# Direct gather indices in the layer-0 edge scores, one-matmul one-head scores, and a segment softmax on 112 or 128 partitions with one bf16 penalty array

**Trace summary.** The page is one execution under the profiler, slowest core; times in us unless marked ns, Lnnn a source line. Parts: engine busy times, 40 slices in busy tenths (PEclk is TensorE's granted clock), DMA queues, the critical chain, the costliest instruction groups (busy, mean ns, idle before and its releaser), DMA issues. The chain is left out here.

```text
span 3994.6 us, 54666 instructions
## 1 busy us (share of the span) xinstructions
PE 2391.8 (60%) x11914; PEld 1588.6 (40%) x11915; DVE 2088.8 (52%) x3995; ACT 1207.7 (30%) x3537; POOL 1806.0 (45%) x1851
## 2 busy tenths in 40 slices
PE   0735555555069954992767188987604366664394
PEld 0422222222035552551456167776404244444242
DVE  5544444444748753336157567778604455556222
ACT  0322111122068910221200166665300355550010
POOL 1465555555035502113045677775471566660213
PEclk9855556555579976996876589998855677776555
DMA  3127777776168824881189678886785444440244
GB/s 125 52 55 196 192 192 193 192 190 178 36 210 220 223 63 143 277 267 53 57 329 396 212 234 246 253 258 191 193 214 158 124 131 127 128 119 4 71 150 134
DMA packets 443166, 677.83 MB, mean 170 GB/s; under 512 B 53053, under 2 KB 319843, under 8 KB 442100
## 3 DMA queue, kind: packets, MB, share of 16 engines
q1 hardware_dynamic: 308160, 342.19, 28.6%
q0 software_dynamic: 87248, 263.43, 23.7%
q10 hardware_dynamic: 47604, 70.36, 4.9%
HBM read 499.47 MB, written 178.14 MB: 170 GB/s over the span
## 5 line engine op out<-in xcount | busy, mean ns | idle before, releaser
L1357 POOL DMA_INDIRECT xn<-table,src_col x572 | 615.7, 1076 | 246.6 <-issue 157.4
L1398 PE MATMUL sum_h_ps<-xn,sum_h_hot 128*128 128x261 f32 (+1 forms) x1936 | 561.5, 442 | 226.2 <-issue 119.9
L844 POOL DMA_INDIRECT arena_b<-table,score_idx x440 | 419.6, 954 | 328.1 <-ACT score_idx L875 176.2
L1398 PEld LDWEIGHTS sum_h_ps<-xn,sum_h_hot 128*128 128x128 f32 x1936 | 405.5, 218 | 374.6 <-issue 199.1
L998 POOL DMA_INDIRECT arena_a<-table,src_col x264 | 278.5, 1055 | 328.8 <-issue 263.8
L1421 DVE TENSOR_TENSOR arena_a<-arena_a,sum_h_ps 128x522 f32 (+1 forms) x440 | 246.4, 560 | 299.0 <-issue 106.9
L928 DVE TENSOR_TENSOR xn<-xn,score_ps_hd 128x512 f32<-128x512 f32 x220 | 150.7, 685 | 371.4 <-remote 319.0
L862 PE MATMUL score_ps_en<-score_enc_rows,score_attr 30*128 30x256 bf16 x440 | 126.7, 386 | 334.4 <-DVE xn L931 279.6
L866 PE MATMUL score_ps_hd<-arena_a,score_hot 128*128 x1320 | 310.0, 403 | 0.0
L887 ACT ACTIVATE xn<-score_ps_en 128x512 f32<-128x512 f32 x220 | 131.1, 597 | 583.6 <-remote 309.5
L1096 PE MATMUL score_h_ps<-score_h_src_terms,score_h_hot 128*128 128x100 bf16 (+1 forms) x2640 | 182.7, 217 | 194.2 <-issue 135.0
(11 more groups left out here) (457 smaller groups left out, 4533.1 us busy)
## 6 DMA issues: line engine op xcount, KB each, us to landing
edge_h<-arena_b SPq DMA_DIRECT2D x110, 528.0 KB
sum_rows<-edge_h SPq DMA_DIRECT2D x220, 264.0 KB, 3.2
arena_b<-kept SPq DMA_DIRECT2D x66, 516.0 KB
kept<-arena_a ACTq DMA_DIRECT2D x56, 516.0 KB
xn_t<-edge_rows SPq DMA_DIRECT2D x110, 256.0 KB, 4.6
score_h_hot<-hots SPq DMA_DIRECT2D x220, 128.0 KB
xn<-kept SPq DMA_DIRECT2D x66, 257.0 KB
arena_a<-in_f_w SPq DMA_DIRECT2D x16, 1024.0 KB, 8.9
```

The lines of the kernel that those rows point to most:

```text
L844: pool.indirect_dma_start(rows[:, q, k, :], None, K.table0[:, :], bass.IndirectOffsetOnAxis(ap=idx[:, q, k:k + 1], axis=0)).then_inc(s_gat ...
L1357: pool.indirect_dma_start(rows[w][:, s, 0:RW], None, table, bass.IndirectOffsetOnAxis(ap=K.src_col[:, w * SUB + s:w * SUB + s + 1], axis=0 ...
L1398: ins = pe.matmul(ps[:, u, b, 0:part], lhsT=hot[:, w % QH, s, :], rhs=rows[w][:, s, b * part:(b + 1) * part], start=(s == 0), stop=(s == S ...
```

**Starting point.**

| | before |
|---|---|
| median of 3 runs | 4002.72 us |
| profiled execution | 3996.16 us |
| its span | 3994.6 us |
| PE, DVE, ACT, POOL busy | 60%, 52%, 30%, 45% |
| granted TensorE clock, mean over the span | 0.727 |
| DMA, mean over the span | 170 GB/s |

**Reference program.**

```python
# layer 0, 8 heads of 32
h = (x @ W.T).reshape(n, H, D)
h_src, h_dst = h[src], h[dst]
alpha = einsum('ehd,hd->eh', h_src, a_src) + einsum('ehd,hd->eh', h_dst, a_dst)
enc = relu(edge_attr @ edge_W.T + edge_b).reshape(-1, H, D)
alpha = alpha + sum(enc * h_dst, axis=-1)
alpha = where(alpha >= 0, alpha, 0.2 * alpha)
ex = exp(alpha - segment_max(alpha, dst)[dst])
attn = ex / maximum(segment_sum(ex, dst)[dst], 1e-10)
out = segment_sum(h_src * attn[..., None], dst) + bias
# layer 1, twice: 4 heads of 128, then 1 head of 256, each edge set with self loops
e = leaky_relu(a_src[src] + a_dst[dst], 0.2)
e = exp(e - segment_max(e, dst)[dst]); alpha = e / segment_sum(e, dst)[dst]
out = segment_sum(h[src] * alpha[:, :, None], dst) + bias
```

**Modification.**

- Layer-0 scores: the gather reads its indices straight from the array of all source indices; the index copies go. Slots grow from five to six. ScalarE copies the gathered source terms into an array, two groups late, and VectorE adds that array once at the end. The destination term becomes a 33rd column of every head (times a column of ones), so the product and the reduction take 264 columns instead of 256 and the separate small addition goes. The attribute loads move from ScalarE's queue to SyncE's; the loops of GpSimd, ScalarE and SyncE are written out.
- Softmax: 440 columns are padded to 448 and cut into 16, 32 or 112 chunks instead of 11, 22 or 110, so the three softmaxes take 128, 128 and 112 partitions (88, 88 and 110 before) with 3584, 1792 and 512 elements (5120, 2560 and 512).
- Penalties: two fp32 arrays become one bf16 array, read at two offsets, and it is loaded in the score stage ahead.
- One-head scores: the three bf16 parts lie side by side in one matmul of 75 columns instead of three accumulated ones of 25, and VectorE's mask and reduction take all parts.

```diff
-C0, C1, C2 = 11, 22, 110
+WSP = 448
+C0, C1, C2 = 16, 32, 112
...
+            def keep(g):
+                q = g % QR
+                sp.wait_ge(s_gath[q], gathered[q] + 16 * GS * (g // QR + 1))
+                sp.dma_start(K.edge_h0[g * GS * P:(g + 1) * GS * P, :].rearrange("(k p) r -> p k r", p=P),
                              rows[:, q, :, 0:ROW0]).then_inc(s_kept[q], 16)
...
+            for g in range(groups):
+                keep(g)
+                if g + Q < groups:
+                    load(g + Q)
...
             pool.wait_ge(s_rest, NT // U)
-            with aligned(pool, 0, turns) as i:
-                for q in range(Q):
-                    pool.wait_ge(s_idx, i * Q + q + 1)
-                    pool.wait_ge(s_kept[q], 16 * (i + 1))
-                    pool.nop(nofuse=True)
-                    for k in range(GS):
-                        pool.indirect_dma_start(rows[:, q, k, :], None, K.table0[:, :],
-                                                bass.IndirectOffsetOnAxis(ap=idx[:, q, k:k + 1], axis=0)).then_inc(s_gath[q], 16)
+            for g in range(groups):
+                q = g % QR
+                if g >= QR:
+                    pool.wait_ge(s_copied, g - QR + 1)
+                    pool.wait_ge(s_kept[q], 16 * (g // QR))
+                for k in range(GS):
+                    pool.indirect_dma_start(rows[:, q, k, :], None, K.table0[:, :],
+                                            bass.IndirectOffsetOnAxis(ap=K.src_col[:, g * GS + k:g * GS + k + 1], axis=0)).then_inc(s_gath[q], 16)
...
-                        pe.wait_ge(s_al, w + G * Q - 1)
+                        pe.wait_ge(s_prod, w + 1)
...
+            def sources(g):
+                q = g % QR
+                act.wait_ge(s_gath[q], gathered[q] + 16 * GS * (g // QR + 1))
+                act.activation(al2[:, g * GS:(g + 1) * GS, :], rows[:, q, :, ROW0:ROW0 + H], ACT.Copy).then_inc(s_copied, 1)
...
-                                  ps_hd[:, m, :, 0:D], ALU.mult).then_inc(s_prod, 1)
-                dve.wait_ge(s_gath[q], gathered[q] + 16 * GS * (i + 1))
-                dve.tensor_tensor(al2[:, bass.ds(w * SUB, SUB), :], ps_hd[:, m, :, D:D + H],
-                                  rows[:, q, m * SUB:(m + 1) * SUB, ROW0:ROW0 + H], ALU.add).then_inc(s_al, 1)
+                                  ps_hd[:, m, :, 0:ROW0], ALU.mult).then_inc(s_prod, 1)
                 dve.wait_ge(s_prod, w + 1 + U2)
-                dve.tensor_reduce(al[:, bass.ds(w * SUB, SUB), :], prod[:, m, :].rearrange("p (s h d) -> p s h d", s=SUB, d=DH0),
+                dve.tensor_reduce(al[:, bass.ds(w * SUB, SUB), :], prod[:, m, :].rearrange("p (s h r) -> p s h r", s=SUB, h=H),
...
+                            if H == 1:
+                                at_k = ps[:, q % Q, k * cols:(k + 1) * cols].rearrange("p (c t) -> p c t", t=TN)
+                                pe.matmul(at_k[:, :, 0:NT], lhsT=hot[:, q, m, 1, s * P:(s + 1) * P],
+                                          rhs=src_terms[:, :, 0, :], start=True, stop=True)
+                                ins = pe.matmul(at_k[:, :, NT], lhsT=hot[:, q, m, 0, s * P:(s + 1) * P],
+                                                rhs=near[:, g * G + m, 0, :], start=True, stop=True)
+                                continue
...
-            for pen, rows in ((pen_p, K.pen_prev), (pen_n, K.pen_next)):
-                sp.dma_start(pen,
-                             bass.AP(tensor=rows.tensor, offset=0, ap=[[L, C], [0, H], [1, L]])).then_inc(s_pen, 16)
...
+            sp.dma_start(pen, bass.AP(tensor=K.pen.tensor, offset=0, ap=[[L, C], [0, H], [1, L + 1]])).then_inc(s_pen, 16)
...
-            dve.wait_ge(s_pen, 32)
-            dve.tensor_reduce(ends[:, 0, 1:2], pen_p, AX, ALU.min)
-            step(dve.tensor_reduce(ends[:, 1, 1:2], pen_n, AX, ALU.min))
+            step(dve.tensor_reduce(inner[:, :], pen[:, 1:L], AX, ALU.min))
+            dve.tensor_tensor(ends[:, 0, 1:2], inner[:, :], pen[:, 0:1], ALU.min)
+            step(dve.tensor_tensor(ends[:, 1, 1:2], inner[:, :], pen[:, L:L + 1], ALU.min))
...
-                dve.wait_ge(s_diff, 1)
-                dve.tensor_scalar(pen_n, pen_n, -1.0 / BIG, None, ALU.mult).then_inc(s_diff, 1)
+                dve.scalar_tensor_tensor(run[:, :], pen_n, -1.0 / BIG, back, ALU.mult, ALU.mult).then_inc(s_diff, 1)
```

More of the change, by code:

```diff
@@ L41 @@
 WP = W // WC
-BIG = 1.0e30
+BIG = 2.0 ** 100
 NEG_SLOPE = 0.2
@@ L61 @@
 KQ = 5
-HELD_AT = 2 * (WS // C1) * P
+HELD_AT = 5120
+PEN_AT = {H0: 9900, H1: 10300, 1: 3100}
 class Program:
@@ L191, in edge_items @@
         last = carve(9)
-        pen_p = carve(10)
-        pen_n = carve(11)
+        pen = carve(10).rearrange("p c e -> p (c e)").bitcast(BF16)[:, 0:WC * EB].rearrange("p (c e) -> p c e", c=WC)
+        pen_tail = st.sbuf("pen_tail", [P, (WSP - WS) + 1], BF16)
         guard = st.sbuf("guard", [1, 1])
@@ L766, in edge_scores_l0 @@
     with Stage(prog, "score0") as st:
-        G, Q, U2 = 2, 5, 2
+        G, Q, U2, QR = 2, 5, 2, 6
         GS = G * SUB
@@ L771, in edge_scores_l0 @@
         near = K.arena_a[:, 0:NT * 3 * (D + H) // 2].bitcast(BF16).rearrange("p (t c d) -> p t c d", t=NT, c=3)
+        near_h = [near[:, :, c, :].rearrange("p t (h r) -> p t h r", h=H) for c in range(3)]
         flat = K.xn[:, :, :].rearrange("p t d -> p (t d)")
         al2 = flat[:, 0:WS * H].rearrange("p (s h) -> p s h", h=H)
-        enc = flat[:, WS * H:WS * H + U2 * SUB * D].rearrange("p (u n) -> p u n", u=U2)
-        prod = flat[:, WS * H + U2 * SUB * D:WS * H + 2 * U2 * SUB * D].rearrange("p (u n) -> p u n", u=U2)
+        enc = flat[:, WS * H:WS * H + U2 * SUB * ROW0].rearrange("p (u n) -> p u n", u=U2)
+        prod = flat[:, WS * H + U2 * SUB * ROW0:WS * H + 2 * U2 * SUB * ROW0].rearrange("p (u n) -> p u n", u=U2)
         rel = st.sbuf("rel", [P, Q, G * EB], BF16)
@@ L783, in edge_scores_l0 @@
         part_is = st.sbuf("part_is", [R, 3])
-        rows = K.arena_b[:, 0:Q * GS * (ROW0 + H)].rearrange("p (q k r) -> p q k r", q=Q, k=GS)
-        idx = st.sbuf("idx", [P, Q, GS], I32)
+        rows = K.arena_b[:, 0:QR * GS * (ROW0 + H)].rearrange("p (q k r) -> p q k r", q=QR, k=GS)
         rest = st.sbuf("rest", [P, 2, NT, H])
@@ L790, in edge_scores_l0 @@
         s_gath, gathered = K.gath, list(K.gathered)
-        s_hot, s_al, s_fin, s_idx, s_terms, s_encw, s_en, s_hd, s_enc, s_prod, s_red = (
-            st.sem(n) for n in ("hot", "al", "fin", "idx", "terms", "encw", "en", "hd", "enc", "prod", "red"))
+        s_hot, s_fin, s_copied, s_one, s_terms, s_encw, s_en, s_hd, s_enc, s_prod, s_red = (
+            st.sem(n) for n in ("hot", "fin", "copied", "one", "terms", "encw", "en", "hd", "enc", "prod", "red"))
         s_round, s_rest = st.sem("round"), st.sem("rest")
-        s_kept = [st.sem(f"kept{q}") for q in range(Q)]
+        s_kept = [st.sem(f"kept{q}") for q in range(QR)]
         h = K.tab0[:, :, :].rearrange("p t (h r) -> p t h r", h=H)[:, :, :, 0:DH0]
-        by_head = [near[:, :, c, 0:D].rearrange("p t (h d) -> p t h d", h=H) for c in range(3)]
+        by_head = [near_h[c][:, :, :, 0:DH0] for c in range(3)]
         h_rest = flat[:, 0:NT * D].rearrange("p (t h d) -> p t h d", t=NT, h=H)
         turns = W // (G * Q)
+        groups = turns * Q
+        LATE = 2
+        L = WSP // C * P
+        pen = K.arena_a[0:C * H, PEN_AT[H]:PEN_AT[H] + L // 2 + 1].bitcast(BF16)[:, 0:L + 1]
+        s_pen = st.sem("pen")
         block = st.block()
@@ L802, in _, with load @@
         def _(sp):
[L803 to L806, removed]
+            def load(g):
+                q = g % Q
+                if g >= Q:
+                    sp.wait_ge(s_hot, g - Q + 1)
+                    sp.wait_ge(s_en, G * (g - Q + 1))
+                planes = K.edge_rows[g:g + 1, :].rearrange("g (m a e) -> g m a e", m=G, a=2)[:, :, 0, :]
@@ L807, in load @@
                 sp.dma_start(rel[:, q, :].rearrange("p (m e) -> p m e", m=G),
                              planes.partition_broadcast(P).rearrange("p g m e -> p (g m) e")).then_inc(s_load[q], 16)
[L810 to L813, removed]
+                sp.dma_start(attr[:, q, :], bass.AP(tensor=K.attr_parts.tensor, offset=g * (G * EB), ap=[[0, 3], [W * EB, R // 3], [1, G * EB]])).then_inc(s_load[q], 16)
@@ L834, in _ @@
+            for g in range(Q):
+                load(g)
+            for g in range(groups):
+                keep(g)
+                if g + Q < groups:
+                    load(g + Q)
+            for q in range(QR):
+                sp.wait_ge(s_kept[q], 16 * len(range(q, groups, QR)))
+            sp.wait_ge(s_pen, 16)
         @block.gpsimd
@@ L849, in _ @@
             pe.sem_inc(s_hd, G * Q)
+            pe.wait_ge(s_one, 1)
             pe.wait_ge(s_terms, SPLITS0)
@@ L854, in _ @@
                     g = i * Q + q
-                    pe.wait_ge(s_hot, g + 1 + Q)
+                    pe.wait_ge(s_hot, g + 1)
                     for m in range(G):
@@ L871, in _ @@
         def _(act):
```

(80 more changed lines are left out.)

39 lines of the change are left out of this document (18 added, 21 removed).

**Estimate beforehand.** The prediction took gather work plus issue gap, 543 us, to bound the layer-0 scores after the change. Gains of 145 + 53 + 25 + 4 + 10 = 237 us gave about 3766 us, range 3715 to 3835.

**Outcome.** The edit saved 2.8% of the run time.

The kernel takes 3889.37 us (median of 8 runs, 3880.65 to 3898.29) where the kernel before takes 4002.34 us: ratio 0.9715, 95% interval 0.97 to 0.9731. It is 113 us faster; the forecast was 237 us faster.

The account below looks back on a forecast made before the run.

Parts of the forecast that it names:

- Layer-0 scores: Layer-0 score stage, 722 us long: cutting the wait on ScalarE's index copy gives 145 of 176 us, the rest kept for queueing.
- a loop: Layer-0 scores: GpSimd's gathers wait for ScalarE's index copy (176.2 us), that for VectorE, and VectorE for gathered rows.
- gather work plus issue gap: Layer-0 scores after the cut: (419.6 + 123.5) / 440 = 1.23 us a gather, 543 us in all; TensorE's 310.0 fit beneath.
- SyncE's single order of stores and loads: Layer-0 scores: this order holds slots back; part of the way to a slower kernel, 4015 us; chance of slower 0.03.
- strongest way to a slower kernel: Denser gathers, stores and loads collide in queues; layer-0 stage lengthens by over 90 us, kernel 4015 us; chance of slower 0.03.
- Layer-0 softmax: Softmax after layer-0 scores: about 35 us from penalties and reductions, 13 from shorter scans, some 5 more; 53 in the sum.
- Four-head softmax: Softmax of the four-head scores, half as long as the layer-0 one: should give about 25 us.
- one-head softmax: Softmax of the one-head scores: should give 4 us.
- One-head scores: One matmul replaces three accumulating ones, 62.2 us busy, but VectorE handles nearly three times the columns; 10 us counted.

**Why the prediction was wrong.**

It forecast 237 us of gain and 113 came: the right direction, and less than half of the size. Of the missing 124 us, 92 belong to the layer-0 scores. Point by point:

- **Layer-0 scores: 145 us forecast; 43 measured by the traces, 53 by putting the old score stage back alone (3941.91 us).** The failing step was that the index copy waits for VectorE "which waits for gathered rows: a loop", and that what remains after cutting it is gather work plus issue gap, 543 us, with TensorE's matmuls fitting beneath. VectorE and ScalarE did not wait for gathered rows: VectorE's addition of them was preceded by 0.0 us of idle time. They waited for TensorE, whose results came late while GpSimd issued indirect gathers: 319.0 us of VectorE's idle time before the change, 248.6 after. In 61 of the changed kernel's 220 windows (blocks of 256 edge slots) ScalarE's relu, which waits for TensorE alone, started 3.6 to 10.1 us after the recorded end of its matmuls. This is the main cause of the missing gain. Without the gathers no relu started more than 0.04 us after that end, and the stage took 390 us instead of 712 (kernel 3576.16 us); with plain transfers of the same number of bytes, issued by SyncE or by GpSimd, none did either and it took 456 and 438 us; with indirect gathers of consecutive rows VectorE's late results stayed (293.4 us) and it took 727. TensorE's 310 us of busy time for the destination rows did not show this, because a recorded matmul's end is a model. No run kept the indirect gathers and lost the late results, so the size of their part, most of the 92 us, is read from the chain of waits and not measured by itself.
- **Cutting the wait on ScalarE did not free the gathers.** GpSimd waited 176.2 us for ScalarE before and still 141.9 after, now for the copy of the gathered terms, which stands behind the relu, which waits for TensorE. With these copies and that wait left out the stage took 791 us: VectorE idled 295.9 us for late results, and GpSimd waited 207.4 us for stores, which stand in SyncE's queue behind loads that wait for TensorE. So both ways from a slot back to GpSimd led over TensorE, the second one by SyncE's single order of stores and loads, which the prediction had named as a danger. What a ring without either would give is not shown.
- **Throughput was not the limit.** The prediction's strongest way to a slower kernel, denser transfers colliding in the queues, did not come about: the DMA share fell from 0.70 to 0.66, and plain transfers ran at 307 and 321 GB/s in this very stage.
- **Layer-0 softmax: 53 forecast, 47.6 measured** (104.5 to 56.9 us), right in mechanism: the wait of 26.8 us for the penalties is gone and each scan went from 10.8 to 7.6 us.
- **Four-head softmax: 25 forecast, 15.5 measured.** Its own instructions went from 61.2 to 39.0 us, a gain of 22, but then the next stage starts 11.6 us after the last of them (4.9 before): GpSimd issues gathers for the aggregation until 2173.3 us and SyncE stores their rows. The one-head softmax, 4 forecast, gained nothing between its stage's ends, 30.4 us both times, though its compute fell from 18.9 to 15.4.
- **One-head scores: 10 forecast, 4.5 measured, and not by the matmuls.** From the stage's start to the last gather it took 150 us both times. From there to VectorE's last reduction it took 85.7 us before and 88.4 after: VectorE's product went from 274 to 472 ns and its reduction from 265 to 466, and VectorE, busy for 21.36 of the 22 us from 2938 to 2960 us, is the limit there, so one matmul for three brings nothing. The gain came from laying out the scores at the end, 110 VectorE instructions in 8.1 us before, 4 in 1.1 after.
- Not forecast: the four-head scores took 3.2 us more. Their compute took 186 us instead of 201, but the next stage began only 18.6 us after its end, at 2133.1 us, and stores of rows gathered ahead were being issued until 2128.7 us. The four-head aggregation, which the change does not touch, took 12.4 us more. Its own instructions took 484 us before, 497 after, and 485 to 506 in the seven other runs; the cause stays open.

That the late results come with the indirect gathers is shown by runs that change only them. The clock is not what sets them apart: with plain transfers its mean was 0.73 and 0.76, so that TensorE ran part of the stage at its lower level, 1.2 GHz, without a late result. Through which part of the chip the gathers reach TensorE, and whether in this stage the matmuls themselves end late or only their signals, is not shown. The Trainium skill, SBUF — State Buffer, section "Who interferes with whom", gives TensorE read ports that it shares with no engine, and says that transfers do not contend with compute engines; by that alone a gather should cost TensorE nothing. The runs differ: 311.9 us of VectorE's idle time before its products with the layer-0 gathers, 2.2 us without. The measurement decides that there is a cost; it need not be one of ports.

**What to carry to other kernels.**

A wait that ends with no recorded instruction behind it is a question: look at what the waiting instruction can wait for in the code, and put beside it the recorded end of the producer, before a loop is drawn. Where GpSimd's indirect gathers run beside TensorE, take TensorE's cost from such stages and not from its recorded busy time. Here the stage got shorter only where the gathers went or took the plain form; a smaller number of indirect gathers was not tried. Before an experiment that cuts one link of a ring, follow every other link back: here a queue's order tied the slots to the same engine. And a shorter stage gains only up to what else ends it: here rows gathered ahead for a later stage.

**What the runs showed of the hardware.**

An indirect gather of 128 rows of 1088 bytes occupies GpSimd for 0.95 us and 0.30 us more until the next; a plain transfer of as many rows takes it 0.54 us. TensorE beside a long run of indirect gathers can fall to a crawl that also shows in its recorded starts. The timeline of TensorE's matmuls in the changed kernel's one-head scores, just before and in such a run:

```profile
2799.22 0.23 PE L1090 MATMUL score_h_ps<-score_h_src_terms,score_h_hot 128*128 128x75 bf16 x1 [0.27 <-issue]
2799.26 0.20 PE L1092 MATMUL score_h_ps<-xn,score_h_hot 128*128 128x3 bf16 x1
2799.32 0.23 PE L1090 MATMUL score_h_ps<-score_h_src_terms,score_h_hot 128*128 128x75 bf16 x1
2799.35 0.20 PE L1092 MATMUL score_h_ps<-xn,score_h_hot 128*128 128x3 bf16 x1
2799.41 0.23 PE L1090 MATMUL score_h_ps<-score_h_src_terms,score_h_hot 128*128 128x75 bf16 x1
```

The same view some 30 us on:

```profile
2828.57 0.23 PE L1090 MATMUL score_h_ps<-score_h_src_terms,score_h_hot 128*128 128x75 bf16 x1 [1.93 <-issue]
2830.68 0.17 PE L1092 MATMUL score_h_ps<-xn,score_h_hot 128*128 128x3 bf16 x1 [1.88 <-issue]
2834.17 0.22 PE L1090 MATMUL score_h_ps<-score_h_src_terms,score_h_hot 128*128 128x75 bf16 x1 [3.33 <-issue]
2836.97 0.17 PE L1092 MATMUL score_h_ps<-xn,score_h_hot 128*128 128x3 bf16 x1 [2.58 <-issue]
2839.77 0.23 PE L1090 MATMUL score_h_ps<-score_h_src_terms,score_h_hot 128*128 128x75 bf16 x1 [2.63 <-issue]
```

A group's eight matmuls, which started within 0.35 us at 2798.45, now take about 22 us: VectorE's products start at 2841.41, 2863.7, 2886.1 and 2908.5 us. Before the change, with sixteen matmuls a group, the same waits were 44.3 us long. The weight loads and matmuls of the crawl start 0.7 us or a small multiple of it apart (2827.18, 2828.57, 2829.27, 2830.68, 2832.77 us). The crawl outlasts the gathers: the last one is issued at 2921.14 us, from 2933 to 2938 us the DMA share is 0.00, and TensorE is quick again only from about 2938 us. The granted clock is 0.50 in the crawl and 0.50 in the quick stretch behind it (2938 to 2960 us), so the clock does not make it. In the layer-0 stage the recorded starts within a window stay close together, and only what waits for them is late. What ends a crawl, and what starts it, the runs do not tell. With plain transfers in the layer-0 stage that stage lost its late results, while the one-head scores, which kept their indirect gathers, still crawled.
